# The 67 periods of the middle stage written straight in the program instead of with a loop

## The edit

All 67 periods are written straight on all five engines, so the number of the period is always a plain integer. Every wait has a constant value, and the empty semaphore increments (settle) are gone. The work of a period, its order and its waits are otherwise the same.

```diff
-UNROLL = 8
...
-        tile_may_start = sem("tile_may_start")
...
-        def at(n, per, c):
-            if isinstance(n, int):
-                return per * n + c
-            s, u = n
-            assert per * UNROLL + c > 0
-            return s * (UNROLL * per) + (per * u + c)
+        tiles_in = [sum(0 <= m - lag < LAST for m in range(n) for lag in RING_LAG) for n in range(LAST + 3)]
 
         def wait(eng, sem_, n, per, c):
 
-            value = at(n, per, c)
-            if not isinstance(value, int) or value > 0:
-                eng.wait_ge(sem_, value)
+            if per * n + c > 0:
+                eng.wait_ge(sem_, per * n + c)
...
-        def periods(eng, body):
-
-            for n in range(UNROLL):
-                body(n)
-            with eng.Fori(1, LAST // UNROLL) as s:
-                for u in range(UNROLL):
-                    body((s, u))
-            for n in range(LAST, LAST + 3):
+        def periods(body):
+
+            for n in range(LAST + 3):
                 body(n)
...
-                for n in range(UNROLL):
-                    period(n)
-                with sp.Fori(1, LAST // UNROLL - 1) as s:
-                    for u in range(UNROLL):
-                        period((s, u))
-                for n in range(LAST - UNROLL, LAST + 3):
+                for n in range(LAST + 3):
                     period(n)
...
-                        if isinstance(n, int):
-                            pool.wait_ge(coef_loaded, (n - 2) // B * 32 + 32)
-                        else:
-                            pool.wait_ge(coef_loaded, n[0] * (UNROLL // B * 32) + ((n[1] - 2) // B * 32 + 32))
+                        pool.wait_ge(coef_loaded, (n - 2) // B * 32 + 32)
...
-                def settle():
-
-                    pe.sem_inc(tile_may_start, 1)
-
                 def ring_tile(n, *tile):
 
-                    value = bank_freed(n, *tile)
-                    if not isinstance(value, int) or value > 0:
-                        pe.wait_ge(ring_emptied, value)
+                    if bank_freed(n, *tile) > 0:
+                        pe.wait_ge(ring_emptied, bank_freed(n, *tile))
...
                         if q == 3:
                             wait(pe, low_used, n, 4, -7)
-                        settle()
...
                     bank = ring_tile(n, "r", j)
-                    settle()
                     for m in range(8):
...
-                periods(pe, period)
+                periods(period)
```

More of the change, by code:

```diff
@@ L366, in mix_phase @@
         WEIGHTS = 2 * (3 + 2 + 1 + 2 + HEADS)
-        def at(n, per, c):
-            if isinstance(n, int):
-                return per * n + c
-            s, u = n
-            assert per * UNROLL + c > 0
-            return s * (UNROLL * per) + (per * u + c)
+        tiles_in = [sum(0 <= m - lag < LAST for m in range(n) for lag in RING_LAG) for n in range(LAST + 3)]
         def wait(eng, sem_, n, per, c):
-            value = at(n, per, c)
-            if not isinstance(value, int) or value > 0:
-                eng.wait_ge(sem_, value)
+            if per * n + c > 0:
+                eng.wait_ge(sem_, per * n + c)
         def live(n, lag):
-            return not isinstance(n, int) or 0 <= n - lag < LAST
+            return 0 <= n - lag < LAST
         def par(n, lag):
-            return ((n if isinstance(n, int) else n[1]) - lag) % 2
+            return (n - lag) % 2
         def tiles_before(n, pos):
-            if isinstance(n, int):
[L390 to L393, removed]
+            return tiles_in[n] + sum(0 <= n - lag < LAST for lag in RING_LAG[:pos])
         def tile_done(n, *tile):
@@ L399, in bank_freed @@
         def bank_freed(n, *tile):
-            m, pos = n if isinstance(n, int) else 40 + n[1], RING_POS[tile]
-            spot = m * RING_LEN + pos - RING_BANKS
+            spot = n * RING_LEN + RING_POS[tile] - RING_BANKS
             while spot >= 0 and not (spot % RING_LEN < len(RING)
@@ L405, in bank_freed @@
                 spot -= RING_BANKS
[L406 to L409, removed]
+            return tiles_before(spot // RING_LEN, spot % RING_LEN) + 1 if spot >= 0 else 0
         def ring_bank(*tile):
@@ L456, in strip_of @@
                 def strip_of(n, ahead):
[L458 to L461, removed]
+                    return (n + ahead) // B, (n + ahead) % B
                 def load_y(n, ahead):
@@ L489, in period @@
                 def period(n):
-                    u = (n if isinstance(n, int) else n[1]) % B
-                    if u == 2 and live(n, 2):
+                    if n % B == 2 and live(n, 2):
                         load_coef(n)
@@ L571, in _ @@
                 pool.wait_ge(consts_loaded, 7 * 16)
-                periods(pool, period)
+                periods(period)
             @block.scalar
@@ L695, in period @@
                             rows_out(n, j)
-                periods(act, period)
+                periods(period)
             @block.vector
@@ L807, in period @@
                             low_minus_high(n, q)
-                periods(dve, period)
+                periods(period)
             @block.tensor
```

## What the kernel has to compute

```python
x_dct = einsum('bchw,kw->bchk', x_in, MW); x_dct = einsum('bchw,kh->bckw', x_dct, MH)
x_tri = blocks of 8 x 8 of x_dct                          # (bs, 1024, 64, 64)
q, k, v = l2norm(split(x_tri @ Wq)), l2norm(split(x_tri @ Wk)), split(x_tri @ Wv)
attn = softmax(einsum('bnhdm,bnhem->bnhde', q, k) * rescale)
x_low = (attn @ v) @ proj_w + proj_b
h1 = gelu(conv1x1(x_dct, c1a_w)); h1 = gelu(depthwise3x3(h1, c1b_w))
x_conv = h1 + x_dct
x_high = gelu(conv1x1(x_conv, c2_w)) + x_conv
x_out = coef * x_low + (1 - coef) * x_high + x_dct        # then both inverse DCTs
return x + x_out
```

## Where the time went without the edit

| | before |
|---|---|
| median of 3 runs | 4405.76 us (4398.98 to 4413.0) |
| the profiled execution: time, span | 4407.47 us, 4405.8 us |
| granted clock, mean | 0.911 |
| busy: PE, PEld | 3775.9 us (86%), 2408.5 us (55%) |
| busy: DVE, ACT, POOL | 2700.5 us (61%), 2390.9 us (54%), 1593.0 us (36%) |
| instructions | 160269 |
| queue q8, kind "instruction" | 555 packets, 9.09 MB |
| queue q14, kind "instruction" | 108 packets, 0.88 MB |
| first and last run of L536 (once per tile) | 658.9 us, 3801.1 us |

### Its profile

The page is one execution under the profiler, slowest core; times in us unless marked ns, Lnnn a source line. Parts: engine busy times, 40 slices in busy tenths (PEclk is TensorE's granted clock), DMA queues, the critical chain, the costliest instruction groups (busy, mean ns, idle before and its releaser), DMA issues. The chain is left out here.

```text
span 4405.8 us, 160269 instructions
## 1 busy us (share of the span) xinstructions
PE 3775.9 (86%) x69392; PEld 2408.5 (55%) x69392; DVE 2700.5 (61%) x3200; ACT 2390.9 (54%) x3721; POOL 1593.0 (36%) x1125
## 2 busy tenths in 40 slices
PE   4788767888998898898889988988888898879998
PEld 1334335666666666666666666666666666533333
DVE  5665425666666566666666556666566665746666
ACT  2445434666665666566656656665666566523332
POOL 0000001555454444455445445454454454510000
PEclk9899877999998989999989989989989899889999
DMA  5575331232222323232222222222322232179999
GB/s 237 228 305 228 152 106 36 46 67 46 63 48 60 63 46 65 46 65 49 56 55 55 60 53 56 55 55 51 63 46 65 46 67 56 31 273 404 404 404 365
DMA packets 738231, 515.08 MB, mean 117 GB/s; under 512 B 610465, under 2 KB 612641, under 8 KB 727329
## 3 DMA queue, kind: packets, MB, share of 16 engines
q1 hardware_dynamic: 694048, 370.88, 30.4%
q10 hardware_dynamic: 34816, 67.12, 3.9%
q0 software_dynamic: 8704, 67.11, 3.7%
HBM read 303.19 MB, written 201.85 MB: 115 GB/s over the span
## 5 line engine op out<-in xcount | busy, mean ns | idle before, releaser
L714 DVE SCALAR_TENSOR_TENSOR psum<-m_h,m_tap_w,psum 128x1024 f32<-128x1024 f32 x1024 | 1314.6, 1284 | 29.4
L718 DVE TENSOR_SCALAR psum<-m_h,m_tap_w 128x1024 f32<-128x1024 f32 x128 | 164.2, 1283 | 997.0 <-ACT m_xc L621 994.8
L526 POOL TENSOR_TENSOR m_hi<-m_hi,m_xc 128x1024 f32<-128x1024 f32 x128 | 303.0, 2367 | 764.0 <-ACT m_hi L581 764.0
L532 POOL TENSOR_TENSOR m_sq<-m_qk 128x512 f32<-128x512 f32 x256 | 266.0, 1039 | 754.9 <-ACT m_qk L609 754.9
L1057 PE MATMUL psum<-i_z_sb,i_idct_h 128*128 128x512 f32 x1024 | 456.9, 600 | 56.2 <-DMA i_z_sb<-z_dram 56.2
L275 PE MATMUL psum<-f_xn,f_dct_h 128*128 128x512 f32 x1024 | 448.6, 601 | 12.8 <-ACT f_xn L235 12.8
L609 ACT ACTIVATE m_qk<-psum 128x512 f32<-128x512 f32 x512 | 307.7, 601 | 186.9 <-PE psum L857 186.9
L857 PEld LDWEIGHTS psum<-m_wqk,m_xd 64*128 64x128 f32 x4096 | 255.2, 191 | 221.0 <-ACT m_qk L609 142.3
L954 PEld LDWEIGHTS psum<-m_wp,m_probs 32*32 32x32 f32 x16384 | 246.5, 106 | 230.4 <-issue 229.2
L838 PE MATMUL psum<-m_dct_w,m_y_st 128*128 128x128 f32 x2560 | 318.9, 286 | 60.1 <-DMA m_y_st<-y_dram 34.4
L1057 PEld LDWEIGHTS psum<-i_z_sb,i_idct_h 128*128 128x128 f32 x1024 | 190.7, 191 | 322.3 <-issue 319.5
(11 more groups left out here) (87 smaller groups left out, 5960.6 us busy)
## 6 DMA issues: line engine op xcount, KB each, us to landing
m_y_st<-y_dram SPq DMA_DIRECT2D x256, 320.0 KB, 5.3
f_x_sb<-x POOLq DMA_DIRECT2D x32, 2048.0 KB, 15.4
y_dram<-f_y_sb SPq DMA_DIRECT2D x64, 1024.0 KB, 7.1
z_dram<-m_out SPq DMA_DIRECT2D x256, 256.0 KB, 3.8
i_z_sb<-z_dram SPq DMA_DIRECT2D x256, 256.0 KB, 11.4
i_x_sb<-x SPq DMA_DIRECT2D x128, 512.0 KB, 13.6
result<-i_o_sb ACTq DMA_DIRECT2D x128, 512.0 KB, 7.5
m_coef<-coef SPq DMA_DIRECT2D x32, 512.0 KB, 6.4
```

The lines of the kernel that those rows point to most:

```text
L526: nc.gpsimd.tensor_tensor(part, part, xc[:, rows], ALU.add).then_inc(u_done, 1)
L714: nc.vector.scalar_tensor_tensor(out=conv_acc, in0=rows, scalar=tap_w[:, t:t + 1], in1=conv_acc, op0=ALU.mult, op1=ALU.add).then_inc(tap_s ...
```

## Timing with the edit

Run time went down by 0.72%.

| | before | after |
|---|---|---|
| median | 4405.61 us (4398.98 to 4413.0, 4 runs) | 4374.82 us (4371.05 to 4383.24, 4 runs) |
| ratio, 95% interval | | 0.9928 (0.9907 to 0.9949) |
| timed again, more rounds | 4407.25 us (11 runs) | 4381.32 us (6 runs): 0.9941 (0.9928 to 0.9955) |
| profiled execution: time, span | 4407.47 us, 4405.8 us | 4375.05 us, 4373.4 us |
| instructions | 160269 | 153133 |

The change saves 26 to 31 us. In the two traces all of it is in the middle stage. From the first to the last run of GpSimd's diagonal product (once per tile) 3801.13 - 658.88 = 3142.3 us passed before and 3769.41 - 660.16 = 3109.3 us after. The first 650 us hold the same busy times in both.

The account below looks back on a forecast made before the run. TensorE was taken to set the pace where the change acts. From 4406 us the forecast took 38 us, 32 us for six jumps and a little of the rest, with registers and increments at nothing: 4367 us, range 4344 to 4393.

Parts of the forecast that it names:

- the size of 38 us: Whole gain forecast for the 56 loop periods: the jumps, 32 us, and a little of the rest, between 25 and 58 us.
- The jumps: TensorE's jump back in the seven-trip loop: six jumps at 5.3 us each by the period, 32 us in all.
- the gaps at scores and norms: Short TensorE gaps, 78.5 and 74.9 us, also in straight periods: instructions seem to arrive late; not touched by the change.
- The increments: Eight empty semaphore increments per period, in straight and loop periods alike; no idle line names their gap, so counted zero.
- The registers: Registers in the loop's waits: straight periods 49.5 us, first trip's 48.9 us each, so removing them should bring nothing.
- a lower bound of the gain: If all 56 loop periods, 49.9 us on average, ran like the straight ones before the loop, 25 us would go.
- The other engines: Rival: ACT, DVE, POOL get instructions anew, release TensorE late, 1 us in each of 56 periods, 4424 us; slower: 0.04.

## Looking back

### Why the prediction came out near, and where its reasons failed

4367 us was forecast, with 4344 to 4393, and 4374.8 us was measured, 4381.3 us when timed again. The direction and the range held, and the size of 38 us was near the 26 to 31 us. But that is luck in good part: of two steps of the sum one gave too much (six jumps at their full price) and one too little (the increments at nothing), and the two errors partly cancelled.

**What the time came from.** Of the 26 us (4381.3 us, timed again), about 16 us come from dropping the empty semaphore increments and about 10 us from writing all engines straight. Measured each against the kernel before:

- TensorE's program alone written straight, its six jumps gone and its increments kept: 1.001, nothing.
- All engines straight, with the empty increments kept: 0.9978, 10 us.
- All engines straight without the empty increments, which is the change: 0.9941, 26 us.

The sizes hold for this order of steps; the increments dropped with the loops kept were not measured.

**The jumps (forecast: six at 5.3 us, 32 us).** The price of a jump was read rightly, even a little low: 4 us without an instruction and then 1.6 us more for the first 40 multiplications, at a granted clock of 0.72; six periods of 55 us against 49 us. With eight jumps more (four periods to a trip) the kernel took 70 us more. The step that failed is that this would fall out of the end. Written straight, the other periods became dearer. The eight periods of the loop's first trip, which hold no jump, took 390.9 us in the loop and 398.9 us straight after the change; with the other four engines straight and TensorE looping they took 389.1 us, with TensorE alone straight 399.0 us. Their gaps without an instruction grew from 22.3 to 26.8 us after the change, and to 31.2 us with TensorE alone straight. Over the whole stage TensorE stood without an instruction for 219.7 us before and 218.1 us after (212.1 us in a second trace). The 25.7 us at the jumps went, and the gaps at the scores and norms grew by 38 us (32 us in the second trace); there, 64 to 128 small multiplications go by in 0.7 to 1.3 us.

These gaps are waits for instructions. The forecast suspected it of the gaps at scores and norms, and the trace's DMA records bear it out: 139 of 142 gaps before and all 134 after end 1.1 to 1.8 us after a packet of instructions has landed, against 39 of 243 and 16 of 244 of the waits that another engine ended. So taking out the jumps saved their own waits for instructions, while the waits elsewhere stayed and grew. The Trainium skill ("Runtime: NRT & Kernel Launch", Instruction fetch mechanics) holds that fetching instructions is hidden behind their issue; in this case, where the multiplications are that small, it is not: 218.1 us of gaps in 3110 us of the stage.

**Where did the 33 us go that the middle stage lost between the first two traces?** From 650 us to the end of the stage (3800 us before, 3770 us after) TensorE was busy 2788.8 us before and 2766.7 us after, 22 us less for the same work: the multiplications of dct fell by 13.7 us (mean 285 to 278 ns in this stage) and those of inverse by 10.6 us (639 to 615 ns), with a mean granted clock of 0.90 before and 0.91 after. The remaining 8 us are idle time. But one trace does not fix this split. In the second trace of the changed kernel the stage was 26 us shorter than before, of which 11 us were busy time and 15 us idle time, at a clock of 0.90 and with inverse at 627 ns. What both traces share is dct at 278 ns, 14 us less, and the timeline of a jump shows where most of it was: 1.6 us for the first 40 multiplications behind the gap, six times. For inverse the cause is open, and half of its gain is gone in the second trace.

**The increments (forecast: zero).** This step failed, in its reading too. It said that no idle line named a gap at the tiles of low or project. The line of low stands in the same view of the kernel before, 9.3 us in 8 gaps, and after the change it is gone. And both kinds of period that were compared, in the loop and straight, held the increments, so comparing them could not price them. All eight put back cost 16 us; four in low or four in project alone stood at 0.996. With increments ahead of low's tiles and TensorE straight, there are 13 to 15 gaps of about 1 us inside low (13.4 to 16.4 us in four traces), and none in the four traces without them. As many increments behind the dct and c1 tiles stood at 0.9951, not separable from the change and about 11 us under the same number in their old places, so it is the place more than the number. How it divides between low and project is open. Why an increment makes a gap is open too: they may stop the sequencer from running ahead, but no run shows it. To drop the increments and keep the loop was not tried, so whether they cost as much with jumps is open.

**The registers (forecast: nothing).** Borne out. Periods with register waits took 49.7 us in a one-trip loop of 32, and the same periods with constants 49.8 us (TensorE alone straight) and 49.6 us (all straight, increments kept). The comparison that the forecast used was worse than it looked, though: straight periods at 49.5 us against a first trip at 48.9 us said that the loop was the faster code, and this was the sign of what the change would give back. The forecast used it only as a lower bound of the gain.

**The other engines (the rival: they run late, 4424 us).** It did not come. With the other four straight and TensorE looping, 4407.7 us, 1.0007. With TensorE straight it is the reverse: their loops hold it up by 14 us, between that kernel (1.001) and all straight with increments (0.9978). One trip of 32 periods on the other engines too, without any jump but with register waits, stood between the two at 0.9994, so how much of the 14 us is jumps is not separated. The trace with TensorE alone straight shows six waits of the dct tiles for ScalarE, 3.4 us; the rest is open.

**Why the loop's body runs with fewer gaps than the same periods straight** is open. Before, the first six of the seven trips had 22 to 27 us of gaps each, those at the jumps left out; after, the same groups of eight periods had 23 to 30 us. It is not that there was less to bring in: these trips took 69 or 70 packets of instructions each, the straight groups 66 or 67. Where the packets begin within a period may decide it, but no run moved that alone.

### What to carry to other kernels

Price a jump at its place in the timeline, gap and slow clock together, but do not book the sum as gain: where the engine is often without an instruction, the gaps may only move, so compare the sum of all such lines and not the one that goes away. A straight period beside a loop period of the same kernel is a free experiment; if it is the slower one, expect the loop's removal to cost that much in each period. When a change takes several things away at once, test the one that looks like nothing, alone. And where a trace has the packets of instructions, set them beside the gaps that nothing seems to end.

### What was not expected of the hardware

- Nearly every gap of TensorE that no semaphore ended (1567 of 1578 in the eleven traces) ended 1.1 to 1.8 us after a 16 KB packet of instructions had landed.
- After a gap of 4 us the granted clock of TensorE was 0.72 over the next 6 us, though the engine was then busy without a break, and the 40 multiplications took 6.36 instead of 4.73 us.
- Eight periods of the same work took 389 and 391 us as the first trip of a loop (two kernels), and 396 to 400 us where they stood straight (eight traces).
- An increment of a semaphore that nobody reads, eight to a period of 49 us among about a thousand multiplications, cost 16 us in 4400 us. The only line that goes with them is that of gaps inside low, 13.4 to 16.4 us with TensorE straight; as many increments elsewhere cost about 11 us less.
- Runs of one kernel spread over more than 20 us: the kernel before 4397.5 to 4419.5 us in 17 runs, the one with the increments back 4384.4 to 4407.5 us in 10. One profile is not enough for a difference of 0.3%.
